# Moving the preparation of slots and weights in the first passes, and the place of one wait in each combination

**Trace summary.** How to read it: one execution, slowest core, us unless ns; L and a number is a source line. 1 busy time by engine, 2 the same in 40 slices (tenths; PEclk the granted TensorE clock), 3 DMA queues, 4 the chain that set the end, 5 groups by cost and what they waited for, 6 DMA issues and landing times.

```text
span 1185.4 us, 26905 instructions
## 1 busy us (share of the span) xinstructions
PE 1113.2 (94%) x8600; PEld 854.5 (72%) x8600; DVE 938.2 (79%) x2195; ACT 735.6 (62%) x1385; POOL 314.5 (27%) x389
## 2 busy tenths in 40 slices
PE   4489999999999889899999999999999999999998
PEld 2378888888888764587786486787486787487787
DVE  4789888888889747997586898576898666998665
ACT  3446567665766445687663697664587664497763
POOL 3647656676567611000021000022000022000012
PEclk9699999999999989999999999999999999999999
DMA  6113432233233343232273031264031355000155
GB/s 191 45 45 81 125 98 85 87 107 119 80 88 95 99 96 100 66 72 57 55 170 78 2 72 45 63 147 103 2 72 32 74 123 130 0 1 1 22 119 128
DMA packets 185519, 94.02 MB, mean 79 GB/s; under 512 B 123680, under 2 KB 176928, under 8 KB 185440
## 3 DMA queue, kind: packets, MB, share of 16 engines
q1 hardware_dynamic: 178384, 75.40, 26.6%
q0 software_dynamic: 5792, 17.05, 4.9%
q10 hardware_dynamic: 1264, 0.53, 0.2%
HBM read 38.42 MB, written 29.36 MB: 57 GB/s over the span
## 4 chain that ended last, share of the span: by engine, by line
PE 66%; DVE 16%; issue 11%; ACT 4%; POOL 2%; DMA 1%; DVEq 1%; SPq 0%; ACTq 0%; POOLq 0%
PE m_wide L2015 14%; PE m_wide L1992 7%; PE m_wide L1978 7%; PE m_wide L1898 6%; PE a_bank L1095 4%; DVE m_Dm L1598 3%; PE a_bank L1107 3%; PE a_bank L1157 2%; DVE m_El L1606 2%; PE m_wide L2003 2%; ACT m_Eh L1781 2%; PE a_bank L1233 2%; PE a_bank L1146 2%; DVE cmax L1569 2%; PE m_wide L1952 2%
## 5 line engine op out<-in xcount | busy, mean ns | idle before, releaser
L1536 POOL DMA_DIRECT2D out_dram<-m_o x64 | 35.4, 553 | 627.1 <-DVE m_o L1720 514.3
L1952 PE MATMUL m_wide<-m_X,m_Eh 128*128 128x257 f16 (+1 forms) x1024 | 171.5, 273 | 2.7 <-DVE m_El L1606 2.7
L1898 PE MATMUL m_wide<-seT,XT 128*128 128x512 f16 x672 | 147.3, 379 | 0.9 <-issue 0.8
L2015 PE MATMUL m_wide<-m_Ph,m_Th 128*128 128x257 f16 x512 | 140.4, 274 | 4.3 <-DVE m_Pl L1645 4.3
L1952 PE MATMUL m_wide<-m_X,m_El 128*128 128x257 f16 (+1 forms) x512 | 139.7, 273 | 0.0
L2015 PE MATMUL m_wide<-m_Ph,m_Tl 128*128 128x257 f16 x512 | 139.4, 272 | 0.0
L2015 PE MATMUL m_wide<-m_Pl,m_Th 128*128 128x257 f16 x512 | 139.1, 272 | 0.0
L1898 PEld LDWEIGHTS m_wide<-seT,XT 128*128 (+1 forms) x672 | 65.5, 98 | 78.5 <-ACT L L1754 1.5
L1952 PEld LDWEIGHTS m_wide<-m_X,m_Eh 128*128 128x128 f16 x1024 | 99.2, 98 | 20.8 <-DVE m_El L1606 3.8
L1754 ACT COPY L<-m_wide 128x512 f32<-128x512 f32 (+1 forms) x112 | 65.1, 584 | 78.6 <-PE m_wide L1898 77.8
L1774 ACT ACTIVATE m_E<-m_Dm,m_eshift 128x512 f32<-128x512 f32 x128 | 92.5, 722 | 23.5 <-DVE m_Dm L1598 22.5
(11 more groups left out here) (198 smaller groups left out, 2712.5 us busy)
## 6 DMA issues: line engine op xcount, KB each, us to landing
L<-in_L_attn_x_dram SPq DMA_DIRECT2D x16, 512.0 KB, 7.2
Mrep<-M_dram SPq DMA_DIRECT2D x32, 256.0 KB
x_dram<-x SPq DMA_DIRECT2D x16, 512.0 KB, 6.6
m_X<-X_dram SPq DMA_DIRECT2D x128, 64.0 KB, 1.8
m_x1t<-x_dram POOLq DMA_DIRECT2D x32, 256.0 KB, 3.5
out_dram<-m_o POOLq DMA_DIRECT2D x64, 128.0 KB, 2.4
M_dram<-M_ SPq DMA_DIRECT2D x16, 256.0 KB, 2.6
X_dram<-Xh SPq DMA_DIRECT2D x16, 256.0 KB, 2.3
```

Of the source, the lines that this page charges most:

```text
L1898: last = pe.matmul(lg[t % 4], XT[:, sx * KD + k, bass.ds((4 * g + t) * P, P)], seT[:, ss, k, z * HS:(z + 1) * HS], start=(c == 0), stop=(c ...
L1952: last = pe.matmul(acc[v][q], e[t % 4][:, qs], X[:, sx, bass.ds(4 * g + t, 1), 0:XW].rearrange("q a n -> q (a n)"), start=first and e is E ...
L2015: last = pe.matmul(co[p], a, pp[:, e, 0:XW], start=(c == 0), stop=(c == 3 * NS - 1))
```

**Old kernel.**

- median of 3 runs: 1190.32 us (1187.75 to 1190.52)
- the profiled execution's own time: 1187.25 us
- its span in the profile: 1185.4 us
- PE busy: 1113.2 us, 94%
- DVE busy: 938.2 us, 79%
- ACT busy: 735.6 us, 62%
- POOL busy: 314.5 us, 27%
- mean granted clock of TensorE: 0.985

**Computes.**

```python
# recurrence, state S of 128 x 128 for each batch
trans = a_t * (I - b_t * k_t k_t^T)
S = S @ trans + b_t * v_t k_t^T
o = (q_t @ S) * g_t
x = x + o @ Wo + bo
# mixture
xn = rms_norm(layernorm(x), gamma_x);  se = rms_norm(slot_embeds, gamma_slot)
logits   = einsum('bsd,etd->bset', xn, se)
dispatch = softmax(logits, axis=1)                 # over the tokens
slots    = einsum('bsd,bset->betd', xn, dispatch)
processed = gelu(slots @ w1) @ w2
combine  = softmax(logits over all slots)
x = x + combine @ processed
```

**Modification.** Passes -2 to 1: in pass -2 the keys' norms, the step sizes, the turned keys and the system of chunk 1 come ahead of work on chunk 0 on GpSimd, ScalarE and TensorE. The low part of `w2` goes from VectorE (one operation) to GpSimd (two). Scaling the slots goes from the front of pass -1 to two halves in pass -2; their high part goes from VectorE in pass -1 to ScalarE in pass 0, their low part from pass -1 to pass 1; the parts of `w1` move within VectorE's passes. To that end the buffers of slots, their parts and `w1` are laid out anew, and the loops of VectorE and ScalarE begin one turn later, with passes 0 and 1 written out. At the end of the recurrence the first two maxima move into pass NCH-2 and tiles 3 to 5 into pass NCH-1. In each combination two waits on Pl move from ahead of the loop to the last two slot groups of the first tile of each turn.

```diff
# GpSimd, ScalarE, TensorE: in pass -2 chunk 1 first (TensorE shown)
+                if at == -2:
+                    if live(i + 3):
+                        turn_keys(i + 3, r)
+                if at == -2:
+                    if live(i + 3):
+                        system(i + 3)
                 if live(i + 2):
                     turn_Z(i + 2, q, 0)
...
-                if live(i + 3):
+                if live(i + 3) and at != -2:
                     turn_keys(i + 3, r)
...
# GpSimd, pass -3
+            def second_weights_low():
+                pool.wait_ge(w2h_ok, 1)
+                pool.tensor_scalar(w2_in, w2_in, WSCALE, None, ALU.mult).then_inc(w2h_ok, 1)
+                pool.wait_ge(w2h_ok, 2)
+                pool.tensor_tensor(w2s[:, 1, :, :], w2_in, w2s[:, 0, :, :], ALU.subtract).then_inc(w2h_ok, 1)
...
# VectorE
                 if at == -2:
...
-                    mixture_weights(3)
-                    mixture_weights(4)
-                if at == -1:
-                    slots_scaled()
-                    slots_high()
                 for s in range(BS - 1):
...
                     if s == 8:
...
+                        if at == NCH - 2:
+                            early_maxima(0)
...
                     if s == 12:
...
+                        if at == NCH - 2:
+                            early_maxima(1)
...
+                if at == -2:
+                    mixture_weights(3)
                 if live(i + 3):
                     system(i + 3, r)
                 if live(i + 3):
                     decays_from_start(i + 3, r, 0)
+                if at == -2:
+                    slots_scaled(0, NS // 2)
                 if live(i + 2):
                     doubling(i + 2, q, 0)
                 if live(i + 3):
                     decays_from_start(i + 3, r, 1)
                 if at == -2:
+                    slots_scaled(NS // 2, NS)
+                if at == -1:
                     mixture_weights(5)
-                if at == -1:
+                if at == 1:
                     slots_low()
                 if at == NCH - 1:
-                    for t in range(3):
+                    for t in range(2, 6):
                         early_maxima(t)
...
-            steps(dve, step)
-            for t in range(3, NT):
+            steps(dve, step, first=1)
+            for t in range(6, NT):
                 early_maxima(t)
...
# ScalarE
+            def slots_high():
+                act.wait_ge(slots_ok, 1)
+                act.wait_ge(w1_ok, 3)
+                act.copy(sp_h[:, :, :], slots_g[:, :, :]).then_inc(slots_ok, 1)
...
                     keys(i + 3, r)
+                if at == 0:
+                    slots_high()
                 if live(i + 3):
                     gates(i + 3, r)
...
# TensorE, the combination
                     for e in range(NS):
                         es = slice(e * P, (e + 1) * P)
+                        if t == 0 and e >= NS - 2:
+                            pe.wait_ge(pc, 1)
+                            pe.wait_ge(Pl_ok[e % 2], cut_to)
...
                 cut_to = value(pe, nb * QS + 1)
-                pe.wait_ge(pc, 1)
-                for p in range(2):
-                    pe.wait_ge(Pl_ok[p], cut_to)
                 with pe.Fori(0, QB - 1) as k:
```

More of the change, by code:

```diff
@@ L187, in attention @@
         slots_g = room_of_L(1, NS * D).rearrange("p (e d) -> p e d", e=NS)
-        sp_h, sp_l = [room_of_L(1, NS * D // 2).bitcast(F16).rearrange("p (e d) -> p e d", e=NS) for n in range(2)]
+        sp_room = room_of_L(1, NS * D)
+        sp_h, sp_l = [sp_room[:, n * NS * D // 2:(n + 1) * NS * D // 2].bitcast(F16)
+                      .rearrange("p (e d) -> p e d", e=NS) for n in range(2)]
         sn2 = sb("sn2", [P, NS])
@@ L196, in attention @@
         w1_in = room[:, 0].rearrange("p (k n) -> p k n", k=KD)
-        w1_g = slots_g[:, :, :].rearrange("p e d -> p (e d)").rearrange("p (k n) -> p k n", k=KD)
+        w1_g = sp_room.rearrange("p (k n) -> p k n", k=KD)
         w2_in = seT[:, :, :, :].rearrange("p s k n -> p (s k n)").bitcast(F32).rearrange("p (f n) -> p f n", f=NF)
@@ L480, in step @@
                 at = i if isinstance(i, int) else None
+                if at == -2:
+                    if live(i + 3):
+                        key_norms(i + 3)
                 if live(i + 2):
                     residual(i + 2, q)
+                if at == -2:
+                    if live(i + 3):
+                        spread_beta(i + 3)
                 if live(i + 2):
@@ L502, in step @@
                 if at == -3:
+                    second_weights_low()
                     slot_norms()
+            def second_weights_low():
[3 more added lines that the diff above has]
+                pool.tensor_tensor(w2s[:, 1, :, :], w2_in, w2s[:, 0, :, :], ALU.subtract).then_inc(w2h_ok, 1)
             def slot_norms():
@@ L703, in mixture_weights @@
                     dve.tensor_copy(w1s[:, 0, :, :], w1_g).then_inc(w1_ok, 1)
[L704 to L707, removed]
                 elif step == 5:
@@ L710, in mixture_weights, with slots_scaled @@
                     dve.tensor_tensor(w1s[:, 1, :, :], w1_g, w1s[:, 0, :, :], ALU.subtract).then_inc(w1_ok, 1)
[L712 to L717, removed]
+            def slots_scaled(first, past):
+                if first == 0:
+                    dve.wait_ge(srn_ok, 1)
+                    dve.wait_ge(w2h_ok, 3)
+                    dve.wait_ge(gxs_ok, 1)
+                for e in range(first, past):
                     last = dve.scalar_tensor_tensor(slots_g[:, e, :], slots_in[:, e, :], srn[:, e:e + 1], gxs[:, :],
                                                     ALU.mult, ALU.mult)
[L720 to L724, removed]
+                if past == NS:
+                    last.then_inc(slots_ok, 1)
             def slots_low():
@@ L977, in slot_norms @@
                 for e in range(NS):
-                    last = act.activation(sp_h[:, e, :], slots_in[:, e, :], ACT.Square, accum_out=sn2[:, e:e + 1])
+                    last = act.activation(slots_g[:, e, :], slots_in[:, e, :], ACT.Square, accum_out=sn2[:, e:e + 1])
                 last.then_inc(sq_ok, 1)
+            def slots_high():
+                act.wait_ge(slots_ok, 1)
+                act.wait_ge(w1_ok, 3)
+                act.copy(sp_h[:, :, :], slots_g[:, :, :]).then_inc(slots_ok, 1)
             def turned_slots(es):
@@ L1014, in step @@
                     keys(i + 3, r)
+                if at == 0:
+                    slots_high()
                 if live(i + 3):
                     gates(i + 3, r)
+                if at == -2:
+                    if live(i + 3):
+                        turned_keys(i + 3)
                 if live(i + 2):
@@ L1064, in _ @@
                 act.sem_inc(L_ok[p], 2)
-            steps(act, step)
+            steps(act, step, first=1)
             for t in range(8, NT):
```

**After the run.** New time over old: 0.9949, so faster.

The changed kernel took 1181.6 us (median of 6 runs, 1180.19 to 1183.82), the kernel before 1188.64 us beside it (6 runs, 1187.75 to 1190.52). The ratio is 0.9949, with a 95% interval of 0.9935 to 0.9963: faster by about 6 us by the ratio (4.4 to 7.7), by 7.0 us by the medians. The forecast was 1180.5 us.

What follows compares the result with a forecast made beforehand. The prediction took a different engine to set the pace in each of three places, VectorE being the chain in the first passes. Gains of 3.5 + 3.3 + 3 = 9.8 us gave 1180.5 us, range 1173 to 1187.

Steps and rivals of the forecast that it cites:

- First passes: Passes -2 to 1: 6.5 us kept of 7.9 leaving VectorE's chain, 3 us taken back, net 3.5 us faster.
- the 7.9 that leave VectorE's chain: First passes: w2's low part 4.44, chunk 1's system waiting for TensorE 2.25, slots' high part 1.23 us; 6.5 kept.
- took back 3 us: First passes: ScalarE's slot cast ahead of pass 0's gates and turned Z, and slots' low part in full pass 1, cost 3 us.
- End of the recurrence: VectorE's last passes: memset (0.9 us) and two tiles of maxima (1.2 us each) move into gaps, 3.3 us, all on the path.
- Combinations: TensorE's 4.3 us idle for Pl, once per batch, covered by six slot groups; 3 us counted, as other waits may follow.
- The rival that was named: GpSimd's two passes for w2's low part, perhaps 9 us, delay the first solve 12 us: near 1193 us; slower: chance 0.04.

**Why the prediction was right in sum and wrong in one of its three terms.**

The main cause of the measured outcome: two parts off the recurrence's first passes won, and the part that gives the change its name lost. Alone, moving the combination's waits made the kernel 4.0 us faster (ratio 0.9966) and moving the maxima 1.7 us (0.9986), while the changes to the first passes made it 2.4 us slower (1.002). What made them lose is one VectorE operation of 2.44 us, the slots' low part, put between two results that TensorE waits for in pass 1: that pass took 7.2 us longer than without it. The whole is 0.9949, 1181.6 us.

**First passes, forecast 3.5 us faster, measured 2.4 us slower.** This is the step that failed, in both of its halves. (M is the system of equations that VectorE makes for each chunk; its starts mark the passes.)

- The forecast kept 6.5 us of the 7.9 that leave VectorE's chain, so it allowed 1.4 us for columns held up by GpSimd. The trace of the changed kernel is 4.5 us ahead at chunk 4, but 2.6 us of that were there at chunk 0 already, and chunk 0's own start varies between 26.9 and 30.9 us over all the profiled kernels. From M of chunk 0 to M of chunk 4 the kernel before and the two with its first passes took 108.8, 111.3 and 108.9 us, the five with the new first passes 106.9, 105.4, 108.7, 105.4 and 107.2: 2.9 us won on average. They were all won by M of chunk 1 (3.6 us on average from M of chunk 0). From chunk 1 to chunk 2 the kernels with the new first passes took 29.9 to 31.4 us against 29.7 to 30.3, so taking the slots' high part, 1.23 us, out of the front of that pass shortened nothing. The largest miss is in chunk 0's columns, as the changed kernel's timeline shows, first VectorE, then GpSimd:

```profile
40.02 0.19 DVE L611 TENSOR_TENSOR tmp<-Mrep,Zc 128x32 f32<-128x32 f32 x1
40.24 2.39 DVE L622 TENSOR_TENSOR Zc<-Zc,tmp 128x32 f32<-128x32 f32 x1
42.67 0.96 DVE L611 TENSOR_TENSOR tmp<-Mrep,Zc 128x28 f32<-128x28 f32 x1
43.66 1.18 DVE L622 TENSOR_TENSOR Zc<-Zc,tmp 128x28 f32<-128x28 f32 x1
44.87 1.18 DVE L611 TENSOR_TENSOR tmp<-Mrep,Zc 128x24 f32<-128x24 f32 x1
```

```profile
40.23 2.35 POOL L416 TENSOR_TENSOR L<-L,bo 128x1024 f32<-128x1024 f32 x1
42.54 1.04 POOL L432 TENSOR_TENSOR L<-a_const,ab 128x512 f32<-128x512 f32 x1
43.54 1.25 POOL L450 TENSOR_TENSOR L<-M_,a_const 128x512 f32<-128x512 f32 x1
44.76 1.25 POOL L438 TENSOR_TENSOR kTg_<-kT,gbc_ 128x512 f32<-128x512 f32 x1
```

  A column operation of 0.2 us lasts until the GpSimd operation beside it is over, one after another. Chunk 0's columns began 7.8 us earlier than before, at 35.3 instead of 43.1 us, but took 14.4 us instead of 10.1. Over the eight traces, counted from M of chunk 0, they began 5.5 us earlier on average and ended only 1.8 us earlier: the hold-up cost 3.7 us and not 1.4. The wait of VectorE for TensorE ahead of M of chunk 1, 2.25 us before, did go, which is most of the rest. The Trainium skill, "GPSIMD Engine Reference", section Specifications, says that GpSimd shares its SBUF interfaces with VectorE and contends with VectorE instructions that have two SBUF inputs; the trace agrees, as these columns have two (0.19 us and then 2.39 us as GpSimd's long operation begins), while an update of Z with one of its inputs in PSUM, at 111.37 us, kept its 0.40 us inside a GpSimd operation of 1.29 us.
- The forecast took back 3 us for the work that lands in full passes: ScalarE's cast in pass 0 and the slots' low part in pass 1. Pass 1 alone lost 7.2 us: it took 31.24 us, and 24.08 us in the kernel whose slots had no low part. VectorE's operation of 2.44 us stood between two updates of Z, and another behind it took 2.28 us beside GpSimd where it takes 1.4 without the first. TensorE had waited 3.08 us when the next update came; then its granted clock was 0.51 (the level of 1.2 GHz) over the next 10 us. From the end of that wait to the matmul that transposes the updates U, later in the pass, it took 9.9 us instead of 5.6. So 3.1 us are the wait and 4.3 us the clock, less small waits that the other kernel has.
- That the place and not the work is the cause was shown by moving the same operation to the end of the same pass: 1175.97 us, 5.6 us faster than the changed kernel by the medians (ratios to the kernel before 0.9886 and 0.9949), with a clock of 1.00 throughout that pass and a pass of 26.23 us. The Trainium skill, "TensorE: Matmul & The Clock Gate", section What's actually happening, says that the clock is halved or not by how busy TensorE has lately been; the traces agree: 0.51 behind an idle piece of 3.08 us, 1.00 behind one of 1.74 us.
- Part of the loss came back behind the recurrence, where no step of the forecast had a term. From the first product of a batch's combination to the first hidden product of the next batch the three kernels with the old first passes took 137.6 to 137.8 us in batches 0 and 1, the five with the new ones 136.3 to 136.9, and all eight 136.0 in batch 2. That is 2.1 us in the two stretches, and it fits the account: 7.2 lost in pass 1, 2.9 won up to it and 2.1 here leave 2.2 us, where 2.4 were timed. Why these stretches are shorter stays open.

**End of the recurrence, forecast 3.3 us.** Right in mechanism, and more likely too large in size: the memset and two tiles of maxima moved into VectorE's waits, and with this part alone the first hidden layer started 2.8 us earlier. Timed it was 1.7 us, between 0.1 and 3.2, so the forecast is a little over the upper end. Over the eight traces the stretch from M of the last chunk to the first hidden layer is 2.5 us shorter on average where the maxima moved, but it scatters by 2 to 3.5 us within either group.

**Combinations, forecast 3 us.** Right in mechanism and too careful in size. TensorE's wait for Pl was 0.96 to 1.11 us in each batch and no other wait ended just behind it: from the first hidden product to the first of the combination each batch gained 1.1 to 1.3 us in every kernel with this part, 4.9 us in all. Timed alone the part gave 4.0 us, between 2.3 and 5.7.

The sum was 9.8 us, the medians differ by 7.0. The forecast time was nearer to the measured one than that, as it was counted down from 1190.3 us, the median of three runs, where six runs beside the changed kernel gave 1188.6. The three parts timed alone add up to only 3.3 us (4.0 + 1.7 - 2.4; their ratios multiply to 0.9972, with an error of some 0.0024 by their three intervals), and the whole kernel's 0.9949 has an error of 0.0014: the gap of 0.0023 is no larger than these errors together, so no interplay of the parts is shown, and none is ruled out. So the total came out near the forecast although its largest term had the wrong sign, and that was luck: two terms that won hid one that lost.

The rival that was named, GpSimd's two passes over the second weights, did take 5.38 and 4.07 us, the 9 us that were feared, and ended at 36.7 us. They held up the slots' norms, which ScalarE had ready by 33.0 us, and behind these the keys' norms; GpSimd's next long operation began at 40.23 us where it began at 38.30 before. The collision with the columns that the rival names did come, at 3.7 us, but no delay of 12 us.

One question stays open. ScalarE's cast of the slots in pass 0 took 1.88 us ahead of the gates, and TensorE stood 1.29 us at 108 us in that pass, which was 1.0 us longer than before, in all five kernels with the new first passes, while the next one was 0.8 us shorter. The cast was never tried at another place.

**What to carry to other kernels.**

When an operation is moved off the chain into a full, steady pass, charge it by its place: look up which engine waits for the result behind it, and whether TensorE's wait grows from some tenths of a microsecond to several (here 3.1), since then the clock's fall may cost more than the wait. Try such filler behind the results that TensorE waits for next, here at the end of the pass. And test each part of a change alone: here a gain in sum hid a part that lost.

**What the runs showed of the hardware.**

- Small VectorE operations with both inputs in SBUF (0.2 us) last as long as the GpSimd operation beside them, up to 2.39 us, and GpSimd slows too: its product with a mask took 3.31 us beside VectorE's 2.44 us operation of that kind, 2.27 us in the same pass without it, beside one of 1.38 us, and 1.25 us with none beside it.
- GpSimd's power function on a few elements doesn't hold VectorE up: from 39.22 to 40.2 us it ran beside four column operations of 0.20 us each.
- An idle piece of TensorE of 3.1 us in pass 1 was followed by a stretch at half clock in all three profiled kernels that had it: clocks of 0.51 and 0.50 over the next 10 us in two, and in the one with the slots scaled in front of pass -1 a mean of 0.58 over 7 us; an idle piece of 1.74 us was followed by none. Of the changed kernel's loss the stretch made 4.3 us and the wait 3.1.
- The length of the idle piece alone doesn't settle it, nor is the slow stretch always that long. At the end of the recurrence a piece of 2.49 us in the changed kernel (up to 473.79 us) was followed by a clock of 0.50 over 2.2 us, while one of 2.52 us in the kernel with the low part at the end of the pass (up to 470.35 us) was followed by 1.00. The kernel before has a piece of 3.87 us in pass -1 (up to 77.53 us); its clock was 0.50 from 79 to 81 us and 1.00 again from 83.
- M of chunk 0 starts anywhere between 26.9 and 30.9 us over eight profiled kernels. Absolute times of two profiles differ by that much before any change acts, so intervals from one event to another are the thing to compare.
